# Moving the shifted half of a padded input by transfers in a two-layer Mamba, expert and attention kernel

**Profiler page.** The page is one execution under the profiler, slowest core; times in us unless marked ns, Lnnn a source line. Parts: engine busy times, 40 slices in busy tenths (PEclk is TensorE's granted clock), DMA queues, the critical chain, the costliest instruction groups (busy, mean ns, idle before and its releaser), DMA issues. The chain is left out here.

```text
span 3019.6 us, 36680 instructions
## 1 busy us (share of the span) xinstructions
PE 2721.9 (90%) x13942; PEld 1727.9 (57%) x13942; DVE 2230.9 (74%) x2586; ACT 1771.4 (59%) x2728; POOL 1735.8 (57%) x565
## 2 busy tenths in 40 slices
PE   5577898899899899899899899789999999999999
PEld 2243665666666666565666566555655556555554
DVE  8899999899999999999999999965344243342420
ACT  5556688688688688777867867623233232332322
POOL 2899888888888888979979978931011010110000
PEclk9788999999999999999999999899999999999999
DMA  7222333343333433333433334341011010010000
GB/s 278 76 75 72 128 133 110 110 143 132 112 123 119 143 113 131 113 113 121 146 118 121 117 119 135 117 158 41 1 35 35 1 35 8 28 36 1 7 8 7
DMA packets 143629, 273.24 MB, mean 90 GB/s; under 512 B 23031, under 2 KB 94174, under 8 KB 142430
## 3 DMA queue, kind: packets, MB, share of 16 engines
q1 hardware_dynamic: 137310, 254.12, 24.7%
q0 software_dynamic: 6144, 16.79, 1.6%
HBM read 230.75 MB, written 40.11 MB: 90 GB/s over the span
## 5 line engine op out<-in xcount | busy, mean ns | idle before, releaser
L1050 POOL TENSOR_TENSOR hs<-u,bb 128x2048 f32<-128x2048 f32 x254 | 1150.9, 4539 | 204.9 <-PE hT L1276 191.7
L1191 DVE TENSOR_TENSOR_SCAN hs<-dA,hs 128x1024 f32<-128x1024 f32 x512 | 1166.2, 2284 | 71.3 <-ACT dA L1096 50.8
L1096 ACT ACTIVATE dA<-dt,cols 128x511 f32<-128x511 f32 x1024 | 658.9, 680 | 260.2 <-DVE hs L1191 256.9
L1276 PE MATMUL hT<-ident,hs 128*128 128x128 f32 x3648 | 527.2, 284 | 176.6 <-DVE held L1203 136.4
L1203 DVE SCALAR_TENSOR_TENSOR held<-hT,ct,held 128x512 f32<-128x512 f32 x880 | 612.8, 740 | 18.2 <-PE hT L1276 17.7
L1276 PEld LDWEIGHTS hT<-ident,hs 128*128 128x128 f32 x3648 | 417.2, 145 | 331.2 <-DVE held L1203 124.8
L1572 ACT ACTIVATE gl<-bank,cols_sb 128x512 f32<-128x512 f32 x192 | 131.4, 687 | 542.5 <-PE bank L1852 542.2
L1852 PE MATMUL bank<-mT,cms_sb 128*128 128x512 f32 x768 | 364.0, 599 | 10.4 <-ACT mT L1566 8.9
L143 POOL COPY cur<-slot 128x8 uint32 (+1 forms) x8 | 1.5, 187 | 608.2 <-DVE held L155 600.0
L1300 PEld LDWEIGHTS moe<-xgT,held 128*128 128x128 f32 x2272 | 280.2, 195 | 70.7 <-issue 64.6
L1300 PE MATMUL moe<-xgT,held 128*128 128x128 f32 x2272 | 283.2, 279 | 0.3
(11 more groups left out here) (242 smaller groups left out, 3516.1 us busy)
## 6 DMA issues: line engine op xcount, KB each, us to landing
held<-wl SPq DMA_DIRECT2D x71, 1024.0 KB
bb<-b_scratch SPq DMA_DIRECT2D x128, 512.0 KB, 4.7
held<-wl SPq DMA_DIRECT2D x71, 512.0 KB
xg<-xg_scratch SPq DMA_DIRECT2D x71, 128.0 KB
yg_scratch<-yg SPq DMA_DIRECT2D x71, 128.0 KB, 1.7
held<-x SPq DMA_DIRECT2D x16, 512.0 KB, 4.6
xg_scratch<-zero SPq DMA_DIRECT2D x8, 1024.0 KB, 7.5
cb<-b_scratch SPq DMA_DIRECT2D x28, 256.0 KB, 5.5
```

Source lines behind the costliest of these rows:

```text
L1050: nc.gpsimd.tensor_tensor(hs[n % HS][:, :, :], u[d][:, :, :], row, ALU.mult).then_inc(dBu_ready, 1)
L1096: last = nc.scalar.activation(dst, src, ACT.Exp, scale=cols[:, at:at + 1])
L1191: nc.vector.tensor_tensor_scan(h, decay, h, 0.0, ALU.mult, ALU.add).then_inc(scan_done, 1)
L1276: last = nc.tensor.transpose(hT[c % 2][:, k * P:(k + 1) * P], hs[n % HS][:, k, c * P:(c + 1) * P], ident[:, :])
```

**Timings so far.**

| | us |
|---|---|
| Median of 3 runs (lowest to highest) | 3021.38 (3020.89 to 3025.69) |
| The profiled execution's own time | 3021.34 |
| Its span | 3019.6 |
| TensorE busy | 2721.9 (90%) |
| VectorE busy | 2230.9 (74%) |
| ScalarE busy | 1771.4 (59%) |
| GpSimd busy | 1735.8 (57%) |

**Reference program.**

```python
def _branch(xz, conv_w, conv_b, Wx, Wdt, bdt, A_log, D):
    x, z = jnp.split(xz, 2, axis=1)
    x = jax.lax.conv_general_dilated(x, conv_w, window_strides=(1,), padding=[(3, 0)], feature_group_count=d_inner, ...) + conv_b[None, :, None]
    x = _silu(x).transpose(0, 2, 1)
    x_dbl = x @ Wx.T
    dt = jax.nn.softplus(x_dbl[..., :dt_rank] @ Wdt.T + bdt)
    ...
    # step: carry = exp(dt * A) * carry + dt * B * x ;  y = sum over 16 states of carry * C
    y = ys.transpose(1, 0, 2) + x * D
    return y * _silu(z.transpose(0, 2, 1))

xz = (hidden @ W_in.T).transpose(0, 2, 1)
out_f = _branch(xz, conv_w, ...)
out_b = _branch(xz[..., ::-1], conv_w_b, ...)
out = ((out_f + out_b[:, ::-1]) / 2.0) @ W_out.T
```

**Patch.** The second of each pair of ScalarE copies into `xpad` (for all sequences but the first) is dropped. In its place the queue of SyncE, once the own half is written, moves it by a transfer from partitions to partitions, and the forward convolution's products wait for the two transfers of their piece. The places of several pieces, of the late decays, of the skip products and of the spare products change as well.

```diff
+        shifted_in = [sem(f"shifted_in{k}") for k in range(DB)]
-        SKIP_AT = 9
+        SKIP_AT = 7
-        BEHIND, TURNED = (1, 2, 3, 4), (0, 1, 2, 3)
+        BEHIND, TURNED = (1, 1, 2, 3), (0, 1, 2, 3)
-        plan(0, "dt", (13, 16, 18, 20))
+        plan(0, "dt", (13, 15, 18, 20))
-        plan(1, "conv", (4, 6, 7, 8))
+        plan(1, "conv", (5, 6, 7, 8))
-        plan(1, "soft", (17,))
-        plan(1, "c", (16,))
+        plan(1, "soft", (16,))
+        plan(1, "c", (14,))
-        SKIP = (0, 1, 2, 3)
+        SKIP = (0, 2, 3, 4)
-        LATE = ((3, 14, 16, 17, 18, 21, 22, 24, 25, 27, 29, 30), (3, 5, 14, 16, 18, 19, 20, 27, 28, 29, 30, 31))
+        LATE = ((2, 5, 6, 14, 17, 18, 21, 22, 24, 25, 27, 28, 29, 30, 31), (3, 5, 14, 18, 19, 20, 27, 28, 29))
-        SPARE = ({10: 1, 13: 1, 15: 1, 17: 1, 20: 4, 25: 4, 26: 1, 27: 1, 28: 1, 29: 3, 31: 1}, {0: 1, 19: 1, 24: 2, 26: 3, 27: 2, 29: 1, 31: 2})
+        SPARE = ({8: 1, 15: 1, 17: 1, 20: 4, 25: 1, 27: 1, 28: 2, 29: 1, 30: 1, 31: 1}, {0: 1, 15: 1, 16: 1, 19: 1, 21: 2, 22: 2, 23: 1, 25: 1, 26: 2, 27: 3, 28: 1, 31: 2})
             elif what == "conv":
+                if d == 0 and not first:
+                    pe.wait_ge(shifted_in[k], 32 * (unit // 2))
...
                 for g in range(2):
-                    own, other = slice(HP * g, HP * (g + 1)), slice(HP * (1 - g), HP * (2 - g))
+                    own = slice(HP * g, HP * (g + 1))
                     last = nc.scalar.activation(xpad[g][own, k, KC - 1:KC - 1 + L], src[own, :], ACT.Copy)
-                    if not first:
-                        last = nc.scalar.activation(xpad[g][other, k, KC - 2:KC - 2 + L], src[own, :], ACT.Copy)
                 last.then_inc(p_used, 1)
...
+        def shift_input(sp, unit, k):
+
+            sp.wait_ge(p_used, use_of("proj", k, unit % 2, unit) + 1)
+            for g in range(2):
+                own, other = slice(HP * g, HP * (g + 1)), slice(HP * (1 - g), HP * (2 - g))
+                sp.dma_start(xpad[g][other, k, KC - 2:KC - 2 + L], xpad[g][own, k, KC - 1:KC - 1 + L]).then_inc(shifted_in[k], 16)
...
                         for n in range(NS):
+                            for what, k in PREP[1 - d][2 * n] + PREP[1 - d][2 * n + 1] if more else ():
+                                if what == "proj":
+                                    shift_input(sp, unit + 1, k)
```

**Effect.** Faster: a run takes 0.5% less time than it did.

The changed kernel takes 3009.41 us (median of 5 runs, 3006.82 to 3011.26); the kernel before took 3022.36 us beside it. The ratio is 0.995, with a 95% interval of 0.9939 to 0.996: faster by half a per cent. The profiled execution has a span of 3007.7 us against 3019.6 us.

The account below looks back on a forecast made before the run. The prediction took VectorE to bound the scan stage. Of a ceiling of about 14 us over seven sequences it counted two thirds, about 10 us, as gained, with nothing for the order: 3011 us, range 2996 to 3025.

Parts of the forecast that it names:

- VectorE bounds the scan stage, and ScalarE has no room at the head of the backward unit: Scan stage: VectorE busy 226.53 of 240 us; at the backward unit's head ScalarE busy 14.87 and 14.30 of 15 us.
- The copies alone could give the 2.0 us that VectorE loses there: Backward unit's head: without the copies VectorE regains up to 2.0 us, at most about 14 us over seven sequences.
- Two thirds of that ceiling stay, 1.5 us per sequence and 10 us in all: Over seven sequences: of at most about 14 us, two thirds is gained, about 10 us, 1.5 us per sequence.
- The new order picks up some idle time or loses some: Scan stage: the new order can recover some of VectorE's other idle time or lose some; no size given.
- The number of spare products hardly changes: TensorE: the count of spare products stays nearly the same; no time given for it.
- The transfers stay hidden, and the queue holds nothing back: Convolution's two 128 KB transfers arrive within some ten microseconds; if the queue delays them, 2 us per sequence lost, 3035 us.

**Why the prediction was right, and where its steps were not.**

The change made the kernel 13 us faster, 0.5% (3009.41 against 3022.36 us). It has two causes of about the same size. The first is that ScalarE no longer makes eight copies in each backward unit that prepares a later sequence. Before, TensorE waited 1.53 us for the first piece's copies to leave the bank, so that its transposes came late and VectorE waited 0.96 us for them; and the copies pushed ScalarE's decays, so that VectorE waited another 1.04 us. Both waits are gone, and on average 1.1 us of that remain at the end of each of the six units after the first sequence's, 6.7 us in all. The second is the new order, which takes 0.6 us from each of the seven forward units, 4.3 us. The last backward unit got 1.1 us shorter, also with the order alone; but it took 108.7 to 115.3 us over the eight kernels, so this term is not shown apart. The transfers alone, in the old order, gave 5.5 us (3017.73 against 3023.26 us); the order alone, with the copies put back, gave 7.1 us (3016.15 us).

- *VectorE bounds the scan stage, and ScalarE has no room at the head of the backward unit.* Right. In the window where VectorE had been busy 13.00 of 15 us it is now busy 15.00 us.
- *The copies alone could give the 2.0 us that VectorE loses there.* Right as far as scan 9: it starts 2.2 us earlier with the transfers alone. But the forecast counted only waits for late decays, and half of these 2.0 us came by way of TensorE, which waited for the same copies.
- *Two thirds of that ceiling stay, 1.5 us per sequence and 10 us in all.* This is the step that failed: 1.1 us stayed, in six units and not seven, since the first sequence's backward unit lost the same copies and gained nothing (116.61 and 116.65 us). The share of two thirds had no reason given. There is one: GpSimd's chain of five operations (product, weighing, product, sum, product) runs almost without a stop from 19 to 42 us of the backward unit, at the same times in both kernels. VectorE, now earlier, waits 1.43 us at scan 12 for its product, and 0.7 us of the lead passes; a later wait of 0.37 us for a decay fell away too, and in the four units whose clock did not fall 1.3 us were left. It was put to the test: with half of one weighing left out, that wait is 0.21 us and the changed kernel takes 3002.18 us, 7.2 us less. The same edit leaves the kernel before where it was (3023.27 against 3023.26 us), where GpSimd only waits 2.12 us for a buffer in place of the work. That 3011 us came near 3009.41 us is luck in part: the forecast put all 10 us on the copies and nothing on the order.
- *The new order picks up some idle time or loses some.* Counted as nothing, and it is over a third of the gain: 4.3 us of 11.9 us in the forward units alone, and 7.1 us when only the order is changed. Its largest part is one line, the weighed sums of the forward unit placed up to one half step earlier: alone, it brings the forward units from 122.13 to 121.44 us, the whole of their gain, yet the kernel gained nothing (ratio 1.0003, interval 0.9991 to 1.0014), since the old order's backward units got longer.
- *The number of spare products hardly changes.* True (512 against 496 recorded, two for each product) and beside the point: where they stand matters. In the old order with the transfers alone, TensorE was busy a third of the time in the second half of a backward unit, its granted clock fell to half, and two spare products of 3.62 us in all and an expert's products of 2.7 us stood ahead of transposes that VectorE waited 2.2 us for. The Trainium skill, page "TensorE: Matmul & The Clock Gate", section "HAM oscillation — how this bites in real kernels", describes a kernel in which the clock falls to half in pauses between groups of products, which there are waits for transfers; this trace agrees, with waits for VectorE as the pauses (busy 0.65 and 0.66 of 2 us at full clock, then a clock of 0.52 and 0.50). The new spare products alone did not mend it, though: with the transfers they took 3019.11 us.
- *The transfers stay hidden, and the queue holds nothing back.* Right in the outcome: TensorE shows no wait that a transfer ended. The margin was read too wide, though. The forecast counted some ten microseconds from the first piece's copies to the copy out of its convolution, but the products that need the shifted half start 4.6 us behind the copies. A shift lands 2.4 us after its issue (a store of that size, from which 1.7 us had been taken, is quicker), and 0.5 to 1.8 us were left over the seven sequences. The Trainium skill, page "DMA: Bandwidth & Descriptors", section "Anatomy of one DMA — SWDGE (gpsimd) path", puts the fixed part of one transfer from GpSimd's queue at about 2.0 us, with its bytes at 436 GB/s on top. That makes an estimate of 2.3 us for 128 KB; the shift's 2.4 us on SyncE's queue agree with it, the store's 1.7 us do not.

What stays open: which edits of the new order keep the second half of the backward unit steadier. The spare products by themselves do not, and in the changed kernel, too, the clock fell in two of the six units, which took 114.3 us instead of 113.65 us.

**What to carry to other kernels.**

When work is taken off an engine that holds up the bound one, look at the next engine whose output the bound one needs, and find where its chain without gaps ends: that time caps the gain up to there, here at 0.7 of 2.2 us. Ask also who else waited for that work: half of what was won here came by way of TensorE. A transfer is hidden if it lands before the first instruction that reads it starts, not before the result of that instruction is used. Read such gains from the starts of the bound engine's instructions, unit by unit; the idle time ahead of the scans stayed at 70 us while the kernel got 12 us faster, as waits for GpSimd had taken the place of waits for decays. Filler work on an in-order engine belongs to the order it was placed for: when the order moves, it can end up ahead of what is waited for, as the two spare products of 3.62 us did here.

**What the runs showed of the hardware that was not expected.**

VectorE's recorded durations differ by 0.4 to 1.1% between the traces (scans 2276 to 2284 ns, weighed sums 732 to 740 ns in the scan stage) while the pace from scan to scan stays at 3.50 us; a difference of that size in busy time does not show a gain. And what a fall of TensorE's clock costs depends on where it lies. With the transfers alone, backward units with one fall 88 us after their start took 113.7 us, the one with a fall at 98 us 114.0 us, and those with falls at 81 and 98 us about 116 us. In the changed kernel, two units with falls at 80 and 101 us took 114.3 us, and those without 113.65 us.
